# One pipeline over 25 slices for the second graph layer's node work and the relation rows, one over ten for the last norms and the store

## The diff under test

`window_sum` ends with the transposed sums in `V`; `turn_back`, and four calls of `node_mm`, are no longer called there. One stage over 25 slices of two blocks does layer 2's sum and product with `X`, their transposes, both linear maps (added in PSUM), bias, leaky ReLU, residual and norm, the transposes of the new features, the relation rows with their stores (ScalarE and VectorE each copy every second piece of 512), and the self products. One stage over ten slices of five blocks turns the sums, does both last norms (squares on ScalarE) and stores each slice.

```diff
-        def window_sum(table, gidx, weight, local, first, dst):
+        def window_sum(table, gidx, weight, local, first):
...
-                turn_back(c, resT, dst)
...
-        def pre2(dve, link):
-            link(dve.tensor_tensor(Z[:, :, :], Y[:, :, :], X[:, :, :], ALU.mult))
-            link(dve.tensor_tensor(Y[:, :, :], Y[:, :, :], X[:, :, :], ALU.add))
-
-        dve_stage(pre2)
-        node_mm(Y, [(w_n1[:, :], V, ACT.Copy, False)])
-        node_mm(Z, [(w_n2[:, :], Y, ACT.Copy, False)])
-
-        def post2(dve, link):
-            link(dve.tensor_tensor(V[:, :, :], V[:, :, :], Y[:, :, :], ALU.add))
-            affine(dve, link, V, None, 0)
-            affine(dve, link, V, None, 1)
-            link(dve.scalar_tensor_tensor(V[:, :, :], V[:, :, :], 0.2, V[:, :, :], ALU.mult, ALU.max))
-            link(dve.tensor_tensor(V[:, :, :], V[:, :, :], X[:, :, :], ALU.add))
-            ln_dve(dve, link, s_rq, s_sd, V, X)
-
-        dve_stage(post2, rows=(I["L2_gnn_b1"], I["L2_gnn_b2"]), n_ln=1)
-
-
+        CB = 2
+        CHUNKS = NB // CB
+        QS = NT * D // 512
         rel_v = rel_t.rearrange("(p b t) d -> p b (t d)", b=NB, t=NT)
-        node_mm(X, [(w_rel[:, k * 512:(k + 1) * 512], rel_v[:, :, k * 512:(k + 1) * 512], ACT.Copy, True)
-                    for k in range(NT * D // 512)])
-        window_sum(rel_t, grel_i, wS, locS, firstS, Y)
-        node_mm(X, [(w_self[:, :], V, ACT.Copy, False)])
-
-        def post3(dve, link):
-            link(dve.tensor_scalar(degs[:, :], degs[:, :], 1e-12, None, ALU.max))
-            link(dve.reciprocal(degs[:, :], degs[:, :]))
-            link(dve.tensor_tensor(Y[:, :, :], Y[:, :, :], bc_last(degs[:, :], D), ALU.mult))
-            ln_dve(dve, link, s_rq, s_sd, Y, Z)
-            affine(dve, link, Z, 0, 1)
-            affine(dve, link, Z, None, 2)
-            link(dve.tensor_tensor(Z[:, :, :], Z[:, :, :], V[:, :, :], ALU.add))
-            link(dve.tensor_tensor(Z[:, :, :], Z[:, :, :], X[:, :, :], ALU.add))
-            ln_dve(dve, link, s_rq, s_sd, Z, Y)
-
-        dve_stage(post3, rows=(I["L3_gnn_ln_gamma"], I["L3_gnn_ln_beta"], I["L3_gnn_bias"]), n_ln=2)
-        load_store([(out.rearrange("(p b) d -> p b d", b=NB), Y[0:PU, :, :])])
...
+            mix = sb(c, "mix", [P, 2, 2, CB, D])
+            mixT = sb(c, "mixT", [P, 2, 2 * CB, P])
+            newT = sb(c, "newT", [P, 2, CB, P])
+            v, sq = sb(c, "v", [P, 2, CB, D]), sb(c, "sq", [P, CB, D])
+            mean, var, root = [sb(c, k, [P, 2, CB]) for k in ("mean", "var", "root")]
+            stage = sb(c, "stage", [P, 2, CB, QS, 512])
+            pT1, pT2 = ps(c, "pT1", [P, 4, P]), ps(c, "pT2", [P, 4, P])
+            pL, pS = ps(c, "pL", [P, 4, D]), ps(c, "pS", [P, 4, D])
+            pR = ps(c, "pR", [P, QS, 512])
+            block = c.enter_context(phase())
+
+            @block.sync
+            def _(sp):
+                for k, r in enumerate((I["L2_gnn_b1"], I["L2_gnn_b2"])):
+                    sp.dma_start(rowb[:, k, :], r.unsqueeze(0).to_broadcast([P, D])).then_inc(s_ld.h, 16)
+                for n in range(CHUNKS):
+                    sp.wait_ge(s_rowa.h, s_rowa.at(n + 1))
+                    sp.wait_ge(s_rowd.h, s_rowd.at(n + 1))
+                    sp.dma_start(rel_v[:, n * CB:(n + 1) * CB, :],
+                                 stage[:, n % 2, :, :, :].rearrange("p b q k -> p b (q k)")).then_inc(s_stored[n % 2].h, 16)
+                for k in range(2):
...
+            @block.tensor
+            def _(pe):
+                def turn_inputs(n):
+                    pe.wait_ge(s_mix.h, s_mix.at(n + 1))
+                    pe.wait_ge(s_copy1.h, s_copy1.at(n))
+                    for k in range(2 * CB):
+                        ins = nc.tensor.transpose(pT1[:, k, :], mix[:, n % 2, k // CB, k % CB, :], ident[:, :])
+                    ins.then_inc(s_turn1.h, 1)
+
+                def linear(n):
+                    pe.wait_ge(s_copy1.h, s_copy1.at(n + 1))
+                    if n:
+                        pe.wait_ge(s_ch.h, s_ch.at(9 * (n - 1) + 1))
+                    for k in range(CB):
+                        nc.tensor.matmul(pL[:, k, :], mixT[:, n % 2, k, :], w_n1[:, :], start=True, stop=False)
+                        ins = nc.tensor.matmul(pL[:, k, :], mixT[:, n % 2, CB + k, :], w_n2[:, :], start=False, stop=True)
+                    ins.then_inc(s_lin.h, 1)
+
+                turn_inputs(0)
+                linear(0)
+                for n in range(CHUNKS):
+                    if n + 1 < CHUNKS:
+                        turn_inputs(n + 1)
+                        linear(n + 1)
+                    pe.wait_ge(s_new.h, s_new.at(n + 1))
+                    pe.wait_ge(s_copy2.h, s_copy2.at(n))
+                    for k in range(CB):
+                        ins = nc.tensor.transpose(pT2[:, k, :], X[:, n * CB + k, :], ident[:, :])
+                    ins.then_inc(s_turn2.h, 1)
+                    pe.wait_ge(s_copy2.h, s_copy2.at(n + 1))
+                    for k in range(CB):
+                        for q in range(QS):
+                            m = (n * CB + k) * QS + q
+                            if m >= QS:
+                                o = m - QS
+                                each = s_od if o % 2 else s_oa
+                                pe.wait_ge(each.h, each.at(o // 2 + 1))
+                            nc.tensor.matmul(pR[:, q, :], newT[:, n % 2, k, :], w_rel[:, q * 512:(q + 1) * 512],
+                                             start=True, stop=True).then_inc(s_rows.h, 1)
+                    if n:
+                        pe.wait_ge(s_rowa.h, s_rowa.at(n))
+                    for k in range(CB):
+                        ins = nc.tensor.matmul(pS[:, k, :], newT[:, n % 2, k, :], w_self[:, :], start=True, stop=True)
+                    ins.then_inc(s_own.h, 1)
+
+            @block.scalar
+            def _(act):
+                def copy_inputs(n):
+                    act.wait_ge(s_turn1.h, s_turn1.at(n + 1))
+                    if n >= 2:
+                        act.wait_ge(s_lin.h, s_lin.at(n - 1))
+                    nc.scalar.activation(mixT[:, n % 2, :, :], pT1[:, 0:2 * CB, :], ACT.Copy).then_inc(s_copy1.h, 1)
+
+                def sqrt(n):
+                    act.wait_ge(s_var.h, s_var.at(n + 1))
+                    nc.scalar.activation(root[:, n % 2, :], var[:, n % 2, :], ACT.Sqrt).then_inc(s_root.h, 1)
+
+                def keep(n, m):
+                    act.wait_ge(s_rows.h, s_rows.at(m + 1))
+                    k, q = m // QS % CB, m % QS
+                    nc.scalar.activation(stage[:, n % 2, k, q, :], pR[:, q, :], ACT.Copy).then_inc(s_oa.h, 1)
+
+                copy_inputs(0)
+                sqrt(0)
+                for n in range(CHUNKS):
+                    if n + 1 < CHUNKS:
+                        copy_inputs(n + 1)
+                    act.wait_ge(s_turn2.h, s_turn2.at(n + 1))
+                    if n >= 2:
+                        act.wait_ge(s_own.h, s_own.at(n - 1))
+                        act.wait_ge(s_stored[n % 2].h, s_stored[n % 2].at(16 * (n // 2)))
+                    nc.scalar.activation(newT[:, n % 2, :, :], pT2[:, 0:CB, :], ACT.Copy).then_inc(s_copy2.h, 1)
+                    for j in range(CB * QS // 2):
+                        if j == 2 and n + 1 < CHUNKS:
+                            sqrt(n + 1)
+                        keep(n, n * CB * QS + 2 * j)
+                    act.wait_ge(s_own.h, s_own.at(n + 1))
+                    nc.scalar.activation(Z[:, n * CB:(n + 1) * CB, :], pS[:, 0:CB, :], ACT.Copy).then_inc(s_rowa.h, 1)
+
+            @block.vector
+            def _(dve):
+                def mixed(n):
+                    if n >= 2:
+                        dve.wait_ge(s_turn1.h, s_turn1.at(n - 1))
+                    at = slice(n * CB, (n + 1) * CB)
+                    dve.tensor_tensor(mix[:, n % 2, 0, :, :], Y[:, at, :], X[:, at, :], ALU.add)
+                    dve.tensor_tensor(mix[:, n % 2, 1, :, :], Y[:, at, :], X[:, at, :], ALU.mult).then_inc(s_mix.h, 1)
+
+                def keep(n, m):
+                    dve.wait_ge(s_rows.h, s_rows.at(m + 1))
+                    k, q = m // QS % CB, m % QS
+                    return dve.tensor_copy(stage[:, n % 2, k, q, :], pR[:, q, :]).then_inc(s_od.h, 1)
+
+                def keep_half(n, half):
+                    if half == 0 and n >= 2:
+                        dve.wait_ge(s_stored[n % 2].h, s_stored[n % 2].at(16 * (n // 2)))
+                    for j in range(half * CB * QS // 4, (half + 1) * CB * QS // 4):
+                        keep(n, n * CB * QS + 2 * j + 1)
+                    if half:
+                        dve.wait_ge(s_od.h, s_od.at((n + 1) * CB * QS // 2))
+                        dve.sem_inc(s_rowd.h, 1)
+
+                dve.wait_ge(s_ld.h, s_ld.at(32))
+                linker(dve, s_v)(dve.tensor_tensor(rowb[:, 2, :], rowb[:, 0, :], rowb[:, 1, :], ALU.add))
+                mixed(0)
```

(158 more changed lines are left out.)

## The program it belongs to

```python
# layer 2
h = (agg + x) @ W1.T + b1 + agg * x @ W2.T + b2
out = jax.nn.leaky_relu(h, negative_slope=0.2)
x = _layernorm(x + out)
# layer 3
W = jnp.einsum('tb,bio->tio', alpha, weight)        # 16 relations
h_all = jnp.einsum('ni,tio->tno', x, W)             # the relation rows: 16 x 128 for each node
msgs = h_all[edge_type, col] * norm_w[:, None]
h = jax.ops.segment_sum(msgs, row, num_segments=n)
h = (h - mu) * jax.lax.rsqrt(var + LN_EPS) * ln_gamma + ln_beta
h = h + bias
h = h + x @ w_self                                  # the self products
x = _layernorm(x + h)
```

## The kernel as it stood

| | us |
|---|---|
| median of 3 runs | 9286.94 |
| lowest and highest | 9285.43 to 9290.86 |
| the profiled execution, its own time | 9328.58 |
| its span in the trace | 9326.8 |

### One profiled run, no edit

One profiled execution on the slowest core, in us unless ns is written; L12 is line 12 of the kernel. 1 busy time (PEld: TensorE's weight loads), 2 busy tenths in 40 slices (PEclk: granted clock), 3 DMA queues, 4 the chain that ended last, 5 costly groups with the idle time before them and its releaser, 6 DMA issues. The chain is left out here.

```text
span 9326.8 us, 121010 instructions
## 1 busy us (share of the span) xinstructions
PE 6357.5 (68%) x25371; PEld 4105.3 (44%) x25371; DVE 5116.9 (55%) x13777; ACT 1286.2 (14%) x3846; POOL 5644.6 (61%) x4337
## 2 busy tenths in 40 slices
PE   3777775017777725999962599999977977544442
PEld 2777674016666612444431344445533543333331
DVE  8888888517777788888856413440020012444445
ACT  0111110014444400000012100000000014000001
POOL 0677776687777778788888544444451000677770
PEclk6555555567777755555556899999988988555555
DMA  7888883638888823444431899999977845211110
GB/s 304 294 306 306 295 298 65 172 43 225 229 226 229 229 45 47 72 74 72 73 25 1 222 321 341 349 348 295 299 206 241 298 151 198 71 50 50 50 50 18
DMA packets 1322558, 1676.15 MB, mean 180 GB/s; under 512 B 591546, under 2 KB 1075255, under 8 KB 1295671
## 3 DMA queue, kind: packets, MB, share of 16 engines
q1 hardware_dynamic: 916010, 1132.20, 38.1%
q0 software_dynamic: 338688, 205.34, 14.8%
q10 hardware_dynamic: 67728, 337.08, 9.4%
HBM read 1194.15 MB, written 480.42 MB: 180 GB/s over the span
## 5 line engine op out<-in xcount | busy, mean ns | idle before, releaser
L342 POOL DMA_INDIRECT wgt_t<-wsum,idx x832 | 1395.6, 1677 | 1028.7 <-DMA wgt_t<-wsum,idx 742.6
L342 POOL DMA_INDIRECT cnt_t<-tot,idx x832 | 1497.2, 1799 | 411.7 <-issue 241.4
L338 POOL DMA_INDIRECT G<-rel_t,gi x880 | 890.2, 1012 | 1189.0 <-ACT gi L1180 921.2
L342 POOL DMA_INDIRECT rec_s<-slot,pos_i x896 | 920.5, 1027 | 510.5 <-issue 449.8
L2143 PE MATMUL pS<-At,Z 128*128 128x448 f32 x2800 | 1077.9, 541 | 77.7 <-DMA At<-cnt_t 77.0
L338 POOL DMA_INDIRECT Z<-kv_t,bw x880 | 930.3, 1057 | 279.7 <-issue 262.6
L1202 PE MATMUL pw<-oh,G 128*128 128x128 f32 x1760 | 574.3, 469 | 593.8 <-DVE oh L1218 386.3
L393 DVE SCALAR_TENSOR_TENSOR hit<-bk,keyC,bw 128x512 bf16<-128x512 f32 x832 | 580.8, 749 | 370.5 <-DMA bw<-wt_d 369.0
L2143 PEld LDWEIGHTS pS<-At,Z 128*128 128x128 f32 x2800 | 521.5, 189 | 588.5 <-issue 483.4
L1915 PE MATMUL pw<-oh,Y 128*128 128x128 f32 x1760 | 695.6, 499 | 106.1 <-DVE Y L1936 106.1
L1202 PEld LDWEIGHTS pw<-oh,G 128*128 128x128 f32 x1760 | 416.5, 320 | 752.2 <-issue 485.4
(11 more groups left out here) (407 smaller groups left out, 9794.8 us busy)
## 6 DMA issues: line engine op xcount, KB each, us to landing
At<-cnt_t SPq DMA_DIRECT2D x300, 1568.0 KB, 9.6
wgt_t<-zt ACTq DMA_DIRECT2D x100, 1568.0 KB
At<-wgt_t SPq DMA_DIRECT2D x100, 1568.0 KB, 8.4
cnt_t<-zt ACTq DMA_DIRECT2D x60, 1568.0 KB
bk<-key_d SPq DMA_DIRECT2D x266, 256.0 KB, 3.8
cnt_t<-zt SPq DMA_DIRECT2D x40, 1568.0 KB
Z<-q_t SPq DMA_DIRECT2D x880, 66.0 KB
u_d<-V SPq DMA_DIRECT2D x220, 256.0 KB
```

The source lines that it names most:

```text
L338: nc.gpsimd.indirect_dma_start(dst, None, table, bass.IndirectOffsetOnAxis(ap=idx.bitcast(U32), axis=0), bounds_check=bound[table.shape[0] ...
L342: nc.gpsimd.indirect_dma_start(table, bass.IndirectOffsetOnAxis(ap=idx.bitcast(U32), axis=0), src, None, bounds_check=bound[table.shape[0] ...
```

## Timing with the edit

The edit saved 1.5% of the run time.

The changed kernel takes 9152.4 us, the median of 4 runs (9126.06 to 9156.57); the kernel before took 9286.19 us beside it (4 runs, 9277.65 to 9290.86). The ratio is 0.9851, with a 95% interval of 0.9831 to 0.9871: faster by about 134 us. The profiled execution took 9154.65 us, its span in the trace is 9152.5 us.

The account below looks back on a forecast made before the run. TensorE was to limit the stretch ahead of the gather: 309 us, 51 saved. Behind the gather 12 + 139 + 7 = 158 us, 54 saved; 9287 - 105 = 9182 us, range 9155 to 9225.

Parts of the forecast that it names:

- the filling: Ahead of the gather: filling the new pipeline was to take 7 us of the 309 us stretch.
- the wait for the bias and parameter rows: Bias rows first, 9 us ahead of the gather; a wait for parameter rows, 10.5 us, stays behind it.
- the waits in a slice: Ahead of the gather: each slice waits about 2 us for two ScalarE copies of turned inputs.
- the slices of the norms: Behind the gather: ten slices of 13 steps over 640 elements, 14 us each, 139 us instead of 113.
- the half clock: Ahead of the gather: slices at half clock after TensorE's idle start were to take 9 us.
- TensorE sets the slice, VectorE hides behind it: Ahead of the gather: TensorE works some 9 us a slice and is the limit; VectorE needs about 8 us.
- 11 us a slice, 275 us in all: Ahead of the gather: TensorE's 9 us a slice plus about 2 us waiting for ScalarE copies, 275 us in all.
- Full clock at 82% busy: Ahead of the gather: TensorE, 82% busy, was expected at full clock; old node products held 0.81 at half busy.
- strongest way to the other side: Waits between rows drop the clock to 0.5, first stretch 225 us longer, about 9400 us; chance of slower 0.05.
- 14 us a slice behind the gather, 139 us: Behind the gather: ten slices with fixed costs and two ScalarE round trips each, 139 us instead of 113.
- The last store ahead of the gather: End of the first stretch: the last store was to take 9 us of the 309 us.
- the one at the end: End of the kernel: the last store was to shrink from 26 to about 7 us.

## Afterwards

### Why the time fell by 134 us, and where the prediction missed

The main cause: ahead of the gather the kernel used to run layer 2's node work and the relation rows one behind the other, 360 us; now VectorE's steps of one slice (bias, leaky ReLU, residual, norm) run beside TensorE's relation rows of the slice before, and the stretch takes 285 us. In the kernel before, VectorE alone held the path for 13.7 us (sum and product) and 69.8 us (from the bias to the norm); TensorE's stages took 69 us for the node products and 194 us for the rows, and 25 slices of 10.55 us still take 264 us, the self products included. What left the path is VectorE's 83.5 us, of which the filling of the pipeline took some 9 us back (an estimate, the difference to the 75 us gained). With the same instructions in the same slices but each slice's transposes, linear maps and norm begun only behind the rows of the one before, the stretch took 441 us and the kernel was no faster than before the change (ratio 1.0014). Behind the gather 70 us were gained: the self products and the turning of the sums left the path, and the wait for parameter rows got shorter (68 us less together, of them 37 us the self products, measured where only their stage was gone behind the gather), the store runs beside the norms (21 us, shown by putting one store back at the end), and the norms in ten slices cost 18 us more.

The prediction had said: faster by 105 us, 9182 us, between 9155 and 9225. The direction and the mechanism held; the time, 9152.4 us, lies just below the range. That it lies only 3 us below is partly chance: with the 145 us of the touched stretches it would be 9142 us. No single term makes the miss. The step that was misread is the wait for the bias and parameter rows, 11 us too much; the waits in a slice (11 us), the slices of the norms (8.5 us) and the half clock (7 us) were sized too large. Point by point:

- **TensorE sets the slice, VectorE hides behind it.** Right. 0.44 us more work on TensorE made each slice 0.44 us longer; 0.46 us more on VectorE changed nothing.
- **11 us a slice, 275 us in all: 9 us of TensorE work and 2 us of waits for two ScalarE copies.** The mechanism is right, the waits were too large: 0.69 and 0.47 us, 1.16 together. Each is one ScalarE copy, of 512 and of 256 elements, where the wait of 1.02 us in the old node products held two copies one behind the other. TensorE's work was 9.39 us. A slice took 10.55 us, 25 of them 11 us less than forecast.
- **9 us for the bias rows, 10.5 us for the parameter rows behind the gather.** This is the step that failed by its reading. Both numbers are VectorE's idle time before the first instruction of a stage, with a load as what ended it. But that idle time begins with VectorE's own last instruction, while other engines still finish the stage before; the load is issued only then. The trace of before, ahead of the first and of the second wait:

```profile
7674.32 1.17 ACT L1121 ACTIVATE Y<-pO 128x128 f32 x5 [0.75 <-PE pO L1103]
7675.76 0.82 SPq L1047 DMA_DIRECT2D rowb<-in_L_gnn_b_dram  x2
```

```profile
9181.21 1.18 ACT L1121 ACTIVATE V<-pO 128x128 f32 x5 [0.75 <-PE pO L1103]
...
9183.53 0.69 SPq L1047 DMA_DIRECT2D rowb<-in_L_gnn_bias_dram  x1
```

  From the end of the work to VectorE's start are 7679.34 - 7675.49 = 3.9 us and 9187.77 - 9182.39 = 5.4 us, and that is what the new stages wait too: 3.90 and 5.40 us. The forecast counted 5 us too many at each. In the kernel with the old norms behind the new pipeline VectorE's idle time was 7.79 us, and again 5.4 us of it lay behind ScalarE's last copy.
- **9 us for slices at half clock after TensorE's idle start.** Too large by 7 us. TensorE stood idle for 5.4 us before its first transposes, and the granted clock was 0.50 behind that; after a wait of 3.5 us in the filling it was 0.50 again until 7583 us, and 1.00 from 7584 us on:

```profile
7579.63 9.13 PE L2346 MATMUL pR<-w_rel,newT 128*128 128x512 f32 x16 [0.47 <-ACT newT L2380]
7592.18 7.13 PE L2346 MATMUL pR<-w_rel,newT 128*128 128x512 f32 x16 [0.47 <-ACT newT L2380]
```

  Of the slices, only the first one's rows met the half clock: from these rows to the next are 12.55 us in place of 10.55, 2 us and not 9. The rest of the half clock fell into the filling, which has a term of its own. That TensorE's idle start was shorter than forecast isn't shown to be the reason: behind 5.4 us of it the clock was at half until 7583 us, and in the kernel before, behind 15.8 us, from 7607 to 7622 us.
- **Full clock at 82% busy.** Right, at 89%. Its strongest way to the other side, a clock that falls between the rows, didn't come with waits of 0.69 and 0.47 us. It is real, though: in the kernel without look-ahead the wait of 4.57 us a slice brought the granted clock down to 0.80, and half-speed matmuls added 1.7 us to each slice beside the wait itself. The Trainium skill, page "TensorE: Matmul & The Clock Gate", section "HAM oscillation — how this bites in real kernels", describes this for waits on a DMA: a wait in each tile throttles the engine again, so that every tile starts slow. The trace agrees, here with a wait on VectorE: two transposes behind it took 0.69 us against 0.38 us without it.
- **14 us a slice behind the gather, 139 us.** Slightly too large: 13.05 us, 130.5 us, with VectorE's waits for ScalarE at 0.80 + 0.27 us. That was 8.5 us. The last store ahead of the gather took 8 us in place of 9, the one at the end 5.1 us in place of 7.

Added up, the forecast was short by 5 + 11 + 7 + 1 = 24 us ahead of the gather and by 5 + 8.5 + 2 = 16 us behind it: 145 us in the traces where it had 105. The timed runs, with the spread of the untouched part, show 134. Roughly 11 of the 40 us come from the one misreading of idle time; the others are terms of the right kind and too large.

### What to carry to other kernels

Where two stages are bound by different engines, cut both into slices and let each slice's small work start one slice ahead; ahead of the gather the look-ahead, not the fusion, is what paid: fused without it the stretch took 441 us, more than the 360 us of the old stages. A wait of 4.57 us left in every slice cost twice, once as time and once as TensorE's clock; waits of 0.69 and 0.47 us cost only themselves. An idle time in a trace starts where that engine stopped, not where its stage began: before a wait is priced, look when the load was issued and what the other engines did until then. The self products, a stage of their own for 33 to 37 us, cost TensorE 11 us once they rode on transposes that were there anyway.

### What the runs showed of the hardware

- In the changed kernel, waits of 0.69 and 0.47 us in slices of 10.55 us left TensorE's granted clock at 1.00; without the look-ahead, one wait of 4.57 us in slices of 17.03 us brought it to 0.80, with the relation rows behind it taking 8.57 us in place of 7.13 us.
- A VectorE step over 640 elements took 0.82 us where one over 6,400 took 6.83 us, and a step over 5 elements 0.17 us: ten slices of a step cost about 1.4 us more than the whole.
- One store of the whole result from 125 partitions at the end ran for 26 us at a DMA share of 0.29 and 123 GB/s; the relation rows' stores from 128 partitions, before the change, ran at a share of 0.70 and 262 GB/s.
- In untouched code the same point of the program lay between 7559 and 7597 us in eight traces, while a touched stretch with the same code repeated to about 1 us. For changes of this size the stretches tell more than the total.
